# First layer's depthwise taps on 96-partition row stacks, with rows loaded and counted earlier

**Profiler page.** The page is one execution under the profiler, slowest core; times in us unless marked ns, Lnnn a source line. Parts: engine busy times, 40 slices in busy tenths (PEclk is TensorE's granted clock), DMA queues, the critical chain, the costliest instruction groups (busy, mean ns, idle before and its releaser), DMA issues.

```text
span 4421.8 us, 75881 instructions
## 1 busy us (share of the span) xinstructions
PE 3671.7 (83%) x23969; PEld 1165.8 (26%) x23997; DVE 3276.5 (74%) x3216; ACT 808.0 (18%) x854; POOL 2194.2 (50%) x1162
## 2 busy tenths in 40 slices
PE   2676499999999959996739665999999999599957
PEld 1233122222222214342213321222222222144422
DVE  2687788888888865777238686888888888476663
ACT  1436500000000021111333462000000000211113
POOL 3127277777877842220002563778777777322100
PEclk9798799999999989998869887999999999799978
DMA  2008699999999961000530387999999999311016
GB/s 89 13 0 306 242 315 324 309 311 318 315 311 315 313 229 34 22 22 0 148 135 0 129 324 235 314 311 315 315 315 312 315 307 308 130 28 28 0 43 163
DMA packets 280972, 880.23 MB, mean 199 GB/s; under 512 B 47193, under 2 KB 80033, under 8 KB 279841
## 3 DMA queue, kind: packets, MB, share of 16 engines
q1 hardware_dynamic: 280864, 878.83, 61.4%
HBM read 696.52 MB, written 153.41 MB: 192 GB/s over the span
## 4 chain that ended last, share of the span: by engine, by line
PE 67%; DVE 11%; issue 9%; DMA 4%; POOL 3%; SPq 3%; ACT 1%; DVEq 1%; ACTq 0%; POOLq 0%
PE ps L1136 27%; PE ps L1110 16%; PE ps L1179 12%; PE ps L1053 4%; PE ps L1220 3%; DVE arena L1380 2%; DMA arena<-padded_images 2%; DVE ps L1404 2%; DVE arena L1409 2%; PE ps L1223 1%; DVE X L1548 1%; PE ps L1080 1%; PE ps L1146 1%; DVE arena L1418 1%; SPq L555 1%
## 5 line engine op out<-in xcount | busy, mean ns | idle before, releaser
L1474 DVE SCALAR_TENSOR_TENSOR arena<-ps,arena 128x1024 f32<-128x1024 f32 x1536 | 1790.4, 1217 | 286.6 <-PE ps L1110 222.3
L747 POOL TENSOR_TENSOR arena<-arena 128x1024 f32<-128x1024 f32 x768 | 1665.4, 2189 | 572.8 <-PE ps L1136 295.0
L1136 PE MATMUL ps<-arena,wq 128*32 128x512 f32 (+1 forms) x10752 | 1318.8, 601 | 0.0
L1110 PE MATMUL ps<-arena,sel 108*128 108x512 bf16 (+1 forms) x3072 | 840.2, 384 | 56.5 <-DMA arena<-product_splits 34.2
L1110 PEld LDWEIGHTS ps<-arena,sel 108*128 108x128 bf16 (+1 forms) x3072 | 205.5, 97 | 958.6 <-DVE arena L1474 570.0
L920 ACT ACTIVATE arena<-ps 128x512 f32<-128x512 f32 x128 | 76.5, 598 | 2072.6 <-PE ps L1136 2072.6
L1179 PE MATMUL ps<-arena,conv1T 128*128 128x512 f32 x768 | 353.4, 623 | 119.7 <-POOL arena L448 98.4
L1136 PEld LDWEIGHTS ps<-arena,wq 128*32 128x32 f32 (+1 forms) x10752 | 272.5, 109 | 673.9 <-issue 620.5
L1179 PE MATMUL ps<-arena,conv2T 128*128 x768 | 355.6, 623 | 29.2 <-DVE arena L1515 29.2
L1053 PE MATMUL ps<-arena 128*128 128x512 f32 x640 | 296.2, 622 | 39.0 <-POOL X L712 31.3
L443 POOL TENSOR_TENSOR arena<-arena 128x576 f32<-128x576 f32 x32 | 47.9, 1496 | 511.4 <-DVE arena L443 501.6
(11 more groups left out here) (163 smaller groups left out, 2671.5 us busy)
## 6 DMA issues: line engine op xcount, KB each, us to landing
arena<-offset_halves SPq DMA_DIRECT2D x768, 512.0 KB, 7.4
arena<-padded_images SPq DMA_DIRECT2D x1024, 164.8 KB, 5.7
padded_images<-arena SPq DMA_DIRECT2D x128, 528.0 KB, 5.4
arena<-padded_images SPq DMA_DIRECT2D x128, 494.2 KB, 6.3
arena<-arena SPq DMA_DIRECT2D x192, 146.1 KB, 3.2
offset_splits<-arena SPq DMA_DIRECT2D x32, 768.0 KB, 4.0
arena<-corners SPq DMA_DIRECT2D x128, 148.5 KB, 2.9
corners<-arena SPq DMA_DIRECT2D x64, 264.0 KB, 2.5
```

The lines of the kernel that those rows point to most:

```text
L747: po.tensor_tensor(A[x % NA], cf[t % NCF], window(1 + kind, b, tap), ALU.mult)\
L1110: last = nc.tensor.matmul(banks(2 * (n % RING) + h), sel[0:k_rows, tap, b % GP, :], st[kind][e][0:k_rows, PX1 * h:PX1 * h + PX1], start=Tr ...
L1136: last = nc.tensor.matmul(rows(banks(6 + b % 2))[C * q:C * q + C], weights, source, start=of_unit < 2, stop=of_unit >= NITEMS // GB - 2)
L1474: stt(out=A[x % NA], in0=rows(banks(2 * (n % RING), 2)), scalar=0.0, in1=window(1 + kind, b, tap), op0=ALU.max, op1=ALU.mult).then_inc(dve ...
```

**Old kernel.**

| what | value |
|---|---|
| median of three runs | 4416.39 us |
| the profiled execution | 4423.59 us |
| its span in the trace | 4421.8 us |
| mean granted TensorE clock | 0.915 |
| TensorE busy | 3671.7 us (83%) |
| VectorE busy | 3276.5 us (74%) |
| GpSimd busy | 2194.2 us (50%) |
| ScalarE busy | 808.0 us (18%) |
| chain that ended last: L1053, the first layer's matmuls | 4% of the span |
| DMA | 880.23 MB, mean 199 GB/s |

**Computes.**

```python
    x = x + _L0_conv_ref(_gn(x), ...)   # the layer that the change is about
    x = x + _L1_conv_ref(_gn(x), ...)   # deformable 3x3 convolution
    x = x + _L2_conv_ref(_gn(x), ...)   # Haar transform, three convolutions, inverse
    x = x + _L3_conv_ref(_gn(x), ...)   # 3x3 convolution of signs, PReLU, 1x1 skip

    def _L0_conv_ref(x, w1, b1, fscale, conv_bias):
        avg = x.mean(axis=(2, 3))
        dyn = avg @ w1.T + b1
        wk = jax.nn.sigmoid(dyn).reshape(b * c, 1, K, K)     # nine taps per image and channel
        y = lax.conv_general_dilated(x.reshape(1, b * c, h, w), wk, padding=1, feature_group_count=b * c)
        y = y.reshape(b, c, h, w) + conv_bias[None, :, None, None]
        return (x - y) * fs * x + y
```

**Modification.** The first layer's rows are no longer normalised ahead of the convolution. For each tile and each of the four images, DMA copies the raw rows of X three times, shifted by one element, into a stack of 3 x 32 partitions; there are three such buffers. Mean and rstd are folded into the weights (w0S, 96 partitions x 32 columns for each image and each row of taps) and the bias (cbe); the stack's edge columns are patched on VectorE. A tile is then 2 halves x 3 rows of taps x 4 images = 24 matmuls, and VectorE reads their sum once. The average of the normalised image comes from the statistics' mean, not from a pass over X. The first three of four parts of X are loaded at the start of the kernel and, for the next group, during the last layer, and their statistics are counted between weight blocks and between output tiles. Of the constants, the 56 selections for idwt, sel and swap are written after those that setup needs; weight loads are issued by two engines. The last layer's output loop is unrolled. In the second group the early loads fetch the first group's rows again, and nothing uses them.

```diff
-        xt = [take(R0 + 2, LW) for _ in range(2)]
+        stk0 = [take(GB, R0 + 2, W) for _ in range(NSTK)]
 # sync
+            for k in range(XPARTS - 1):
+                load_rows(k, slice(0, 1))
             sy.wait_ge(consts_made, VEC_CLEARED)
             for dst, src in loads:
                 sy.dma_start(dst, src).then_inc(w_loaded, 16)
-            sy.wait_ge(consts_made, CONSTS)
+            sy.wait_ge(consts_made, SETUP_CONSTS)
...
                 sy.wait_ge(o_ready, 2 + N0 * g)
-                for k in range(XPARTS):
-                    sy.dma_start(X[:, PADR + XR * k:PADR + XR * k + XR, :], ...)
+                load_rows(XPARTS - 1, ds(g, 1))
+                for i in range(N0):
+                    if i == 0:
+                        sy.wait_ge(setup_act, 4)
+                        hold(sy, x_loaded[0], 16 * (g + 1))
+                    if i == NSTK:
+                        hold(sy, pads_ready, 2 * g + 1)
+                    if i >= NSTK:
+                        hold(sy, conv0_ready, 1 + g * N0 + i - 2)
+                    if i % 4 == 3 and i // 4 + 1 < XPARTS:
+                        hold(sy, x_loaded[i // 4 + 1], 16 * (g + 1))
+                    top = 1 if i == 0 else 0
+                    for b in range(GB):
+                        lo, at = C * b, PADR + i * R0 - 2 + top
+                        many = (R0 + 2 - top) * W
+                        sy.dma_start(stk0[i % NSTK][0:3 * C, b, top:R0 + 2, :].rearrange("p h w -> p (h w)"),
+                                     placed(X[lo:lo + C, at:at + 1, W - 1:W], [[XROWS * W, C], [1, 3], [1, many]]))\
+                          .then_inc(stk0_loaded[i % NSTK], 16)
...
                 stack_signs(0, 0)
-                with sy.Fori(0, N3 // 2 - 1) as j:
...
+                for i in range(N3):
+                    if i + 1 < N3:
+                        stack_signs(i + 1, (i + 1) % 2)
+                    store_output(i)
+                    if i % 2 and i // 2 < XPARTS - 1:
+                        load_rows(i // 2, ds(1 - g, 1))
 # scalar
+            for dst, src in turned_loads:
+                ac.dma_start(dst, src).then_inc(w_turned_loaded, 16)
...
-                with ac.Fori(0, 8) as c:
-                    ac.activation(junk..., X[:, ds(c * 16 + PADR, 16), :], ACT.Identity,
-                                  bias=nmr[:, 0:1], scale=rstd[:, 0:1],
-                                  accum_out=avgp[:, ds(c, 1)]).then_inc(avg_part, 1)
 # gpsimd
+                    if i + 1 < N0:
+                        hold(po, *stack_landed(g, i + 1))
+                    hold(po, y_step, 4 + g * N0 + i + 1)
+                    po.tensor_tensor(X[:, PADR + i * R0:PADR + (i + 1) * R0, :], y[u], r[u], ALU.add).then_inc(x0_done, 1)
 # tensor
-                            for t in range(PE_TAPS0):
-                                a = t // 3 + 4 * h
-                                last = nc.tensor.matmul(rows(banks(2 * u + h)), diag[:, t, :],
-                                                        xt[u][:, a:a + 4, 1 + t % 3:1 + t % 3 + W], ...)
+                for i in range(N0):
+                    pe.wait_ge(y_step, g * N0 + i + 1)
+                    hold(pe, patched, g * N0 + i + 1)
+                    for h in range(HALVES):
+                        for ky in range(3):
+                            at = R1 * h + ky
+                            for b in range(GB):
+                                last = nc.tensor.matmul(rows(banks(2 * (i % 4) + h)[C * b:C * b + C]), w0S[0:3 * C, b, ky, :],
+                                                        stk0[i % NSTK][0:3 * C, b, at:at + R1, :],
+                                                        start=ky == 0, stop=ky == 2)
+                    last.then_inc(conv0_ready, 1)
 # vector
+                if n < 6:                       # between the weight blocks of setup
+                    if n % 2 == 0:
+                        ve.wait_ge(x_loaded[n // 2], 16)
+                    for c in range(4 * n, 4 * n + 4):
+                        image_stats(c)
...
+                for i in range(N0 + 2):
+                    u = i % 2
+                    hold(ve, x0_done, g * N0 + i + 1)
+                    if i < N0:
+                        ve.wait_ge(sq_ready, 1 + g * N0 + i + 1)
+                        stt(out=r[u], in0=sq[u], scalar=v(V_FS), in1=X[:, PADR + i * R0:PADR + (i + 1) * R0, :], ...)
+                        if i + 1 < N0:
+                            hold(ve, *stack_landed(g, i + 1))
+                            patch_columns(i + 1, 0)
+                        ve.wait_ge(conv0_ready, 1 + g * N0 + i + 1)
+                        stt(out=y[u], in0=rows(banks(2 * (i % 4), 2)), scalar=cbe[:, 0:1], in1=q[u], ...)
+                    if i >= 2:
+                        for h in range(2):
+                            image_stats((i - 2) * 2 + h)
...
+                    if i in STATS_AFTER:        # (6, 7, 10, 11, 13, 14), in the last layer's loop over output tiles
+                        n = STATS_AFTER.index(i)
+                        if n % 2 == 0:
+                            hold(ve, x_loaded[n // 2], 16 * (g + 2))
+                        for c in range(4 * n, 4 * n + 4):
+                            image_stats(c)
```

**Effect.** Run time went down by 3.2%.

The changed kernel takes 4278.95 us, the median of four runs (4276.29 to 4280.86), against 4418.17 us for the kernel before on the same chip: a ratio of 0.9682, 95% interval 0.9665 to 0.9698, 139 us faster. The profiled execution took 4276.29 us, with a span of 4274.5 us; that of the kernel before took 4423.59 us, with a span of 4421.8 us. The forecast was 4259 us.

A forecast was written before the change was run, and what follows sets the result against it. The prediction took DMA's stack copies to bound the first layer's loop. From 4416 us, loops -80, first head -54, second head -31 and last layer +8 gave 4259 us, 8 in 10 between 4195 and 4320.

The forecast's parts named there:

- The loop: First layer's loop in each group: DMA copies bound it at 8.7 us a tile, about 135 us instead of 175, 80 together.
- Slower copies: First layer's stack copies at half rate: 17.4 us a tile, 275 us a loop, kernel 4539 us; chance of slower 0.04.
- the three ready stacks: First layer's loop: three stacks are there beforehand, and thirteen follow at 8.7 us each.
- The head of the first group: Ahead of the first group's loop: first matmul at about 97 us instead of 151.2, 54 us less.
- The head of the second group: From the last layer's end to the second group's first matmul: 30 us needed instead of 61.5, 31 less.
- The last layer: Last layer: early loads queue ahead of sign stacks and VectorE counts between outputs, 4 us more a group, 8 together.

**Why the forecast held in total and missed one term.**

The forecast was 4259 us with a range of 4195 to 4320; the kernel took 4279, against 4418 before. The main cause of the 139 us is twofold. The first layer's two loops became 46.1 and 44.9 us shorter, as five of six VectorE passes over a tile and ten wide matmuls gave way to 24 narrow matmuls and one pass. The work ahead of the loops became 49.8 and 29.4 us shorter. The last layer gave 27.3 us back. With 4.4 us less in the layers that the change leaves alone, these make the 147.3 us between the two traced executions, which lie further apart than the medians.

**The loop: right, and for the stated reason.** The forecast said that the new DMA copies, not TensorE, would bound it, at 226 GB/s and 8.7 us a tile, 135 us in all. It took 130.4 and 131.6 us instead of 176.5, with the copies at 219 to 260 GB/s once the queue was full. With half of the copies it took 93.1 us, and with a third of the matmuls left out 129.7 us: the copies are the bound, shown from both sides. The rate was read off the last layer's sign stacks, the nearest copies of the same kind. It was a little low, and 80 us forecast for two loops became 91. A pass of TensorE counted 97.9/768 = 0.127 us, so 48 of them took 6.1 us a tile where the forecast had 7, and VectorE's 84.1 us were 5.3 us a tile where it had 4.5; neither changes anything under copies of 8 us.

**Slower copies: did not come.** The forecast's way to a slower kernel was half that rate because three reads start 4 bytes apart in one partition. With one read each of 96 partitions instead, the loops took 132.4 and 135.2 us: the overlap costs nothing that shows. The price put on this way did not fit the forecast's own count either: 275 us a loop is 16 tiles at 17.4 us, while 13 tiles, the number that it let follow the three ready stacks, would give about 248 us.

**The head of the first group: right.** Forecast 54 us less, measured 49.8. The selections are 17.7 us of it: with all constants again ahead of setup, and nothing else changed, the matmuls began 17.7 us later and the kernel took 4298 us. A further 17.0 us lie between the combined statistics and the first matmul, where before ScalarE's averaging pass stood, from 123.9 to 142.9 us. The remaining 15 us (32.8 - 17.7) are put down to the early load and counting of x; neither this share nor that of the averaging pass was tried alone.

**The head of the second group: right in size, and partly for the wrong reason.** Forecast 31 us less, measured 29.4. The forecast put the early counting among its causes. With the 24 early statistics moved behind the last layer, the combined statistics came only 0.5 us later, since VectorE otherwise waits 14.45 us for the last part of x. So of the 12.6 us that were saved up to the combined statistics, the rest is put down to three parts of x being there already, and the 16.8 us behind them to the averaging pass; neither was tried alone.

**The last layer: the term that was mis-sized.** The forecast allowed 4 us a group for loads that queue ahead of sign stacks and for counting between outputs. It was 13.7 and 13.6 us, 27.3 in place of 8, so 19 us too little. The loops gave 11 us more than forecast and the untouched layers 4, the two heads 6 less, so the terms leave 10 of the 20 us by which the total missed. The other 10 lie outside the terms: the traced executions differ by 147 us and the medians by 139, and the forecast started from 4416 us where the later median is 4418. That a longer last layer met shorter loops was luck. The layer's loss was all the queue: with the same loads issued behind the next stacks, the layer took 145.7 and 147.0 us, against 147.1 and 147.2 before the change. With the counting moved out it still took 162.0 and 159.8 us. The step that failed priced three loads of 2.1 MB ahead of the stacks, and the counting, at 4 us together, with no row to size it by. But the copies queued behind it could not even be issued at their pace (11.33 us for twelve instead of 8.03), and TensorE stood three times for a stack before the change as well (14.5 us), so nothing was there to absorb the delay. In the first group its waits grew to 23.7 us, one of them to 10.15 us. The other 4.5 of the 13.7 us followed from these waits: TensorE was busy for 116.9 us at a granted clock of 0.81, where it had been for 112.4 us at 0.85 before the change and was for 111.3 us at 0.85 with the loads behind the stacks. After the longer waits the next 36 passes took 4.03 us and later ones 2.13; the forecast had no term for this. The Trainium skill, page DMA: Bandwidth & Descriptors, section Queues, rings and completion order, states that descriptors on an engine are consumed in the order of their ring. By that rule a stack behind a load waits for the load's bytes, and the trace agrees, with the 10.15 us wait.

**What stays open.** Why copies within SBUF stay near 235 GB/s, where x from DRAM came in at 364 to 452 GB/s at the start of the changed kernel. The source's partitions are not the reason: spread over 96 they gave 197 to 249 GB/s. Nor is the time to issue a copy: its median was 1.8 us in the changed kernel and 0.6 us in that run. The Trainium skill, page SBUF — State Buffer, section Door 1: The DMA port swizzle, gives an asymptote of about 218 GB/s for DMA over 32 partitions and 436 over all 128. The loop's 235 GB/s lie near the first figure, but as their reason the run with 96 source partitions speaks against it, since these reach ports of both halves; another destination was not tried.

**What to carry to other kernels.**

When DMA takes over the shaping of operands, price a tile by its bytes and by the rate that copies of the same kind already show in the trace, and compare that with the engine times: here 8.4 us a tile (1.97 MB at 235 GB/s) stood against 6.1 of TensorE (97.9 us over 16 tiles), and of the 83 us that a loop lost with half of the copies (176.5 to 93.1) the change gave 46. A prefetch into an idle buffer is free only if its issue stands behind the small copies that an engine waits for: the same three loads cost 13.7 us a layer ahead of them and nothing that shows behind. Moving work out of a serial head pays only down to the next input; the early counting was worth 0.5 us, as the last load had to be waited for anyway.

**What was not expected of the hardware.**

TensorE's busy time did not follow its work. With the same 768 passes in the loop it was 97.9 us at a granted clock of 0.89, and 86.7 us at 0.98 once the copies no longer made it pause; with only 512 passes and the same pauses it was 85.8 us at 0.74. The clock has two levels, 1.2 and 2.4 GHz; a granted clock of 0.74 is a mean over stretches at either. The Trainium skill, page TensorE: Matmul & The Clock Gate, section What's actually happening, says that the throttled state is the default and activity releases it; the traces agree, with 0.74 where TensorE did least in the same 130 us. So a third less to multiply saved 12 us of busy time instead of 33. In a loop that waits for DMA the busy time is more than the engine needs: 97.9 us where 86.7 were enough, so its slack is larger than it looks.

Copies within SBUF ran at 219 to 260 GB/s with the DMA engines shown busy nearly all the time, while loads from DRAM ran at 364 to 452 GB/s at the same busy share. The DMA view of the changed kernel, 0 to 60 us in 40 slices, has the three early parts of x come in from slice 2 on, at that rate in slices 3 to 11:

```profile
DMA  0999999999999996101989973200000000000000
GB/s 0 251 437 393 452 430 409 418 364 423 367 347 140 81 35 18 3 0 27 204 238 339 363 226 81 46 5 0 0 0 0 0 0 0 5 0 0 0 0 0
```

A full busy share alone says nothing on how many bytes could move.

VectorE's first operation of a tile (L1447), with two operands in SBUF, took 1.27 us where GpSimd stood and 2.38 us in the mean of the first loop, where it mostly starts under GpSimd's residual addition (L752). The same operation of the kernel before (L1373) took at most 1.29 us in all 32 tiles. Timeline of one tile (start, us):

```profile
141.60 2.36 POOL L752 TENSOR_TENSOR X<-arena 128x1024 f32<-128x1024 f32 x1 [7.08 <-DVE arena L1453]
142.54 2.51 DVE L1447 SCALAR_TENSOR_TENSOR arena<-arena,vec,X 128x1024 f32<-128x1024 f32 x1
```

It ends 1.09 us after the addition, as if it had waited for its end. That is read from these rows; no run tried it apart.
